# Halving the first two chunks of a gated-attention FFN kernel, and reordering its first weight loads

## The chip, the cores and the metric

The kernel runs on one core of one Trainium2 chip. The metric is device time in microseconds (us) of one execution. The time shown below is the median of three runs. The engines are TensorE (PE, with its weight loads PEld), VectorE (DVE), ScalarE (ACT), GpSimd (POOL) and SyncE (SP), which only issues transfers here.

## The reference

```python
x = L0_attn_x                                   # (4, 512, 512) f32
xn = layernorm(x)
# attention of one head, width 128
qkv = xn @ Wqkv + bqkv; q, k, v = split(qkv)
s = softmax(q @ k.T / sqrt(128)) @ v @ Wo + bo
# gated FFN, width 1792, ternary int32 weights with a scale per row
gate = xn @ (gate_t * gate_s[:, None]).T
up   = xn @ (up_t * up_s[:, None]).T
y = (silu(gate) * up) @ (down_t * down_s[:, None]).T
out = x + s * silu(y)
```

## The kernel before

All four batches (b = 0 to 3, 512 tokens each) go through one program. float32 operands are split into a float16 "hi" and a float16 "lo" part, and a product is a sum of two or three float16 matmuls. The FFN's 1792 columns are 14 chunks of 128. For a chunk, `gate_chunk(b, c)` on TensorE issues 8 gate and 8 up matmuls of 512 tokens. ScalarE then takes the tanh of the gate, VectorE makes `gate_act` and `hidden`, ScalarE rounds `hidden` to `hid_hi`, and GpSimd subtracts to get `hid_lo`. Chunks alternate between two pairs of PSUM banks: (2, 3) for even and (6, 7) for odd ones. A chunk's gate matmuls wait until VectorE has read the bank two chunks back.

Every engine has one instruction stream in an order written out by hand. It is strict: an instruction that waits holds up all behind it.

The start, for b = 0. Four tiles of 128 tokens of x are loaded, tile by tile (`load_x`). VectorE takes statistics (`first_stats`, `first_variance`) and gets the reciprocal root by a guess and three Newton rounds, each two tiny instructions (`first_newton(t, k)`, k = 0 to 5). `first_shift` finishes tiles 0 and 1. ScalarE applies the norm to tiles 0 and 1, VectorE to tiles 2 and 3 (`first_apply`). TensorE transposes a tile by four matmuls against the identity (`transpose_first_xn`). ScalarE copies a half (256 tokens, two tiles) as `xn_hi` in two instructions, and VectorE subtracts to get `xn_lo`, again two for a half. Before that TensorE runs warm-up matmuls on ones: `WARM_UP` gives how many before tile 0, before tile 1 and after tile 1.

Chunk 0 alone is done in two halves of 256 tokens (`first_chunk_hi(h)`, `first_chunk_lo(h)`), which start when all four tiles have been transposed. After it comes a matmul that sums squares of the gate and up scales over the partitions (`GU_NORM_BANK`). VectorE turns its result into `w_scale` and `hid_scale`, which `hidden` needs. ScalarE's first tanh waits for `scales_made` 2, which is `hid_scale`. ScalarE also squares Wqkv (in two parts), Wo and the bias. Three small matmuls (`NORM_BANK`, line 1113) sum these squares ahead of chunk 2, and from them follow the scales of `wqkv_hi` and `wqkv_lo`.

TensorE's order after that is chunks 2 and 3, `project_qk(0)`, chunk 4, `scores(0)`, chunks 5 to 7, `project_v(0)`, and so on. `scores(0)` waits until GpSimd has made the lo parts of q and k (`take_qkv_lo`, line 336). These follow two evacuations on ScalarE (lines 393 and 398) and two casts on VectorE (line 680). On GpSimd they stand behind `hid_lo` of chunk 3 (line 346), which needs `hid_hi` of chunk 3.

Transfers. The gate and up weights are int32 in memory and are cast to float16 by GpSimd's queue (q0), in 7 pairs of gate and up of 256 columns (`load_gate_up(k)`, pair k serves chunks 2k and 2k+1, semaphore `gu_loaded[k]`). Before, pairs 0 to 2 are issued once x tile 1 has landed. Pair c+3 follows `hid_lo` of chunk c, for c = 0 to 3. SyncE's queue (q1) carries all the rest: x of batch 0; once its last tile has landed Wqkv in two parts, Wo, x of batch 1, two row vectors broadcast to all partitions, x of batch 2, and the copy of x for the output.

Of the kernel before, what the change touches and what calls it, by code (L numbers as in the profile page):

```python
# [12 lines left out]
P = 128  # L13
# [11 lines left out]
def gated_attention_ffn(nc, x, wqkv, bqkv, wo, bo, gate_t, up_t, down_t, gate_s, up_s, down_s, out):  # L25
# [3 lines left out]
    TT = S // P  # L29
    HC = H // P  # L30
# [3 lines left out]
    HT = TT // 2  # L34
    WARM_UP = (24, 1, 1)
    LN_STEPS = 13
# [5 lines left out]
    WP = FF // PF  # L42
# [7 lines left out]
    with ExitStack() as ctx:  # L50
# [34 lines left out]
        gate_w = sb("gate_w", [P, HC, FF], F16)  # L85
        up_w = sb("up_w", [P, HC, FF], F16)
# [53 lines left out]

        xt_bank = lambda h, g: psum[:, ((0, 1), (6, 7))[h][g], :].rearrange("p (j s) -> p j s", j=2)
        first_part = lambda half, h, g: half[:, 0, 2 * g:2 * g + 2, bass.ts(h, HS)]
        wo_bank = lambda t: side_bank(t + 1)
        O_BANK = side_bank(0)
        Q_BANK, K_BANK, V_BANK = side_bank(1), side_bank(2), side_bank(3)
        NORM_BANK = psum[:, 0, 0:2]
        GU_NORM_BANK = psum[:, 4, 0:1]
        WARM_BANK = psum[:, 3, 0:P]
# [95 lines left out]
        def _(sp):  # L244
            def load_x(b):
                for t in range(TT):

                    if b == 2 and t == 0:
                        sp.wait_ge(xt_full, 2)
                    elif b > 2:  # L250
                        sp.wait_ge(xrows_lo_made, (b - 3) * TT + (t + 1))
                    sp.dma_start(x_sb(b)[:, t, :], x_tiles[b, t]).then_inc(x_loaded[b % 2][t], 16)  # L252
# [34 lines left out]
            load_x(0)  # L287
            sp.wait_ge(x_loaded[0][TT - 1], 16)
            for n in range(2):
                sp.dma_start(wqkv_sb[:, bass.ts(n, HC // 2)], wqkv_rows[:, bass.ts(n, HC // 2)]).then_inc(  # L290
                    wqkv_loaded[n], 16)
            sp.dma_start(wo_sb[:], wo).then_inc(wo_loaded, 16)
            load_x(1)
            sp.dma_start(bo_row[:], bo.to_broadcast([P, H])).then_inc(rows_loaded, 16)
# [14 lines left out]
        def _(pool):  # L309
# [7 lines left out]
            def load_gate_up(k):  # L317
                for w, rows in ((gate_w, gate_rows), (up_w, up_rows)):
                    pool.dma_start(w[:, :, bass.ts(k, PF)], rows[:, :, bass.ts(k, PF)]).then_inc(gu_loaded[k], 16)  # L319
# [29 lines left out]
            pool.wait_ge(x_loaded[0][1], 16)  # L349
            for k in range(3):  # L350
                load_gate_up(k)
            for b in range(B):
                for c in range(FC):
                    take_hidden_lo(b, c)
                    if b == 0 and c == 3:
                        take_qkv_lo(0, range(0, 2))
                    if b == 0 and c < 4:
                        load_gate_up(c + 3)
                    if b == 0 and c == 6:
# [18 lines left out]
        def _(act):  # L378
# [101 lines left out]
            square_wqkv(0)  # L480
            act.wait_ge(scales_made, 2)
            gate_tanh(0, 0)
# [93 lines left out]
        def _(dve):  # L576
# [197 lines left out]
            first_guess(1)  # L774
            for k in range(2):
                first_newton(0, k)
                first_newton(1, k)
            first_stats(2)
            for k in range(2, 4):
                first_newton(0, k)  # L780
                first_newton(1, k)
            first_variance(2)
            first_newton(0, 4)
            first_newton(1, 4)
            first_stats(3)
            first_newton(0, 5)
            first_newton(1, 5)
            first_negate(2)
            first_variance(3)
            first_shift(0)  # L790
            first_shift(1)
            first_guess(2)
            first_negate(3)
            first_newton(2, 0)
            first_guess(3)
            for k in range(1, 6):
# [146 lines left out]
        def _(pe):  # L943
# [128 lines left out]

            def first_chunk_hi(h):
                cols = bass.ts(h, HS)
                pe.wait_ge(gu_loaded[0], 32)
                for bank, w in ((gate_bank(0), gate_w), (up_bank(0), up_w)):
                    for j in range(HC):
                        pe.wait_ge(xhi_made, 2 * h + j // 2 + 1)
                        nc.tensor.matmul(bank[:, cols], w[:, j, 0:P], xn_hi[:, 0, j, cols], start=(j == 0), stop=False)

            def first_chunk_lo(h):
                cols = bass.ts(h, HS)
                for bank, w, full in ((gate_bank(0), gate_w, gate_full), (up_bank(0), up_w, up_full)):
                    for j in range(HC):
                        pe.wait_ge(xlo_made, 2 * h + j // 2 + 1)
                        last = nc.tensor.matmul(bank[:, cols], w[:, j, 0:P], xn_lo[:, 0, j, cols], start=False,
                                                stop=(j == HC - 1))
                    if h == 1:
                        last.then_inc(full, 1)
# [10 lines left out]
            transpose_first_xn(1)  # L1100
            warm_up(WARM_UP[2])
            transpose_first_xn(2)
            transpose_first_xn(3)
            first_chunk_hi(0)
            first_chunk_lo(0)
            first_chunk_hi(1)
            first_chunk_lo(1)
            pe.wait_ge(gu_square_made, 1)
            nc.tensor.matmul(GU_NORM_BANK, ones[:], square_parts[:, 2:3], start=True, stop=True).then_inc(gu_norm_full, 1)
            gate_chunk(0, 1)  # L1110
            pe.wait_ge(xlo_made, HC)
# [80 lines left out]
```

## Time and profile before

| | us |
|---|---|
| median of 3 runs | 372.77 |
| lowest and highest | 372.28, 373.88 |
| the profiled execution's own time | 372.91 |
| its span, first to last instruction | 371.1 |

| engine | busy us | share of the span |
|---|---|---|
| PE | 363.8 | 98% |
| DVE | 217.1 | 58% |
| ACT | 138.1 | 37% |
| POOL | 119.6 | 32% |

The busy share is a mean over stages with different limits. Idle time of TensorE is what can be won directly. Idle time of another engine tells where that engine is not the limit. The granted TensorE clock is 1.000 of full speed over the whole span.

### The profile page before, as it was taken

Reading aid. Unit: us, or ns where it says so; the run is one execution under the profiler, and the core shown is the slowest. Engines: PE = TensorE matmul, PEld = TensorE weight load, DVE = VectorE, ACT = ScalarE, POOL = GpSimd, SP = SyncE. Lnnn points to the kernel's source line nnn. Section 1 sums busy time; section 2 is a strip of 40 time slices with the busy share of each in tenths; the row PEclk is TensorE's granted clock in tenths of the full one; section 3 lists DMA queues with packets and bytes.
Section 4 is the critical chain, followed back from the end, with each engine's and each line's share of the span. In section 5 each row is a group of like instructions: output and inputs, shape, how many; then the busy total and the mean of one; then the engine's idle time right before and its main releaser. Section 6 shows DMA issues by size and latency. Waiting matters only on the chain.

```text
span 371.1 us, 5420 instructions
## 1 busy us (share of the span) xinstructions
PE 363.8 (98%) x2092; PEld 189.5 (51%) x2092; DVE 217.1 (58%) x455; ACT 138.1 (37%) x241; POOL 119.6 (32%) x113
## 2 busy tenths in 40 slices
PE   7989999999999999999999999999999999999996
PEld 7744464464474444644456444464447444444445
DVE  6678877766666654377657655334256665443336
ACT  2663665325116443333212744233211654334101
POOL 5066348837101234432600234433200123433100
PEclk9999999999999999999999999999999999999999
DMA  7999546950014444000014643000001450000011
GB/s 170 297 305 193 74 99 106 157 53 1 28 72 143 99 99 129 0 3 0 19 40 132 98 99 71 2 1 2 0 28 72 137 91 14 2 0 1 2 57 57
DMA packets 54585, 27.36 MB, mean 74 GB/s; under 512 B 39328, under 2 KB 48544, under 8 KB 54560
## 3 DMA queue, kind: packets, MB, share of 16 engines
q1 hardware_dynamic: 39504, 21.51, 22.3%
q0 software_dynamic: 14624, 5.51, 12.8%
q8 instruction: 16, 0.26, 0.3%
q10 hardware_dynamic: 432, 0.02, 0.1%
q14 instruction: 9, 0.07, 0.1%
HBM read 20.99 MB, written 4.19 MB: 68 GB/s over the span
## 4 chain that ended last, share of the span: by engine, by line
PE 93%; DMA 5%; POOL 1%; DVE 0%; issue 0%; SPq 0%; DVEq 0%
PE psum L946 56%; PE psum L1068 26%; DMA up_w<-in_up_t 4%; PE psum L963 4%; PE psum L968 2%; PE psum L1034 1%; PE psum L1033 1%; PE psum L1022 1%; PE psum L1017 1%; PE psum L1016 1%; PE psum L1036 1%; DMA x_both<-in_x 1%; POOL gate_w L319 0%; POOL up_w L319 0%; SPq L252 0%
## 5 line engine op out<-in xcount | busy, mean ns | idle before, releaser
L346 POOL TENSOR_TENSOR hid_lo<-hidden,hid_hi 128x512 f16<-128x512 f32 x56 | 65.5, 1169 | 208.1 <-ACT hid_hi L452 208.0
L1068 PE MATMUL psum<-down_w,hid_hi 128*128 128x512 f16 (+2 forms) x336 | 88.8, 308 | 0.0
L1068 PE MATMUL psum<-down_w,hid_lo 128*128 128x512 f16 (+2 forms) x336 | 88.4, 308 | 0.0
L946 PE MATMUL psum<-xn_hi,gate_w 128*128 128x512 f16 x220 | 83.4, 379 | 1.4 <-DMA up_w<-in_up_t 1.4
L946 PE MATMUL psum<-xn_hi,up_w 128*128 128x512 f16 x220 | 83.4, 379 | 0.0
L946 PE MATMUL psum<-xn_lo,up_w 128*128 128x512 f16 x220 | 83.4, 379 | 0.0
L946 PE MATMUL psum<-xn_lo,gate_w 128*128 128x512 f16 x220 | 83.4, 379 | 0.0
L452 ACT ACTIVATE hid_hi<-hidden 128x512 f16<-128x512 f32 x56 | 35.2, 629 | 94.5 <-DVE hidden L729 94.5
L723 DVE SCALAR_TENSOR_TENSOR gate_act<-gate_act,psum 128x512 f32<-128x512 f32 x56 | 38.4, 685 | 51.8 <-ACT gate_act L447 51.7
L729 DVE SCALAR_TENSOR_TENSOR hidden<-gate_act,hid_scale,psum 128x512 f32<-128x512 f32 x56 | 41.9, 748 | 10.6 <-PE psum L946 9.3
L447 ACT ACTIVATE gate_act<-psum,tanh_scale 128x512 f32<-128x512 f32 x56 | 38.1, 681 | 25.4 <-PE psum L946 22.7
L1068 PEld LDWEIGHTS psum<-down_w,hid_lo 128*128 128x128 f16 x336 | 32.9, 98 | 21.0
L1068 PEld LDWEIGHTS psum<-down_w,hid_hi 128*128 128x128 f16 x336 | 32.9, 98 | 20.9
L457 ACT ACTIVATE probs<-probs 128x512 f32<-128x512 f32 (+2 forms) x24 | 11.7, 488 | 75.2 <-DVE probs L738 75.2
L946 PEld LDWEIGHTS psum<-xn_hi,gate_w 128*128 128x128 f16 x220 | 21.6, 98 | 26.7 <-DMA up_w<-in_up_t 1.5
L946 PEld LDWEIGHTS psum<-xn_hi,up_w 128*128 128x128 f16 x220 | 21.5, 98 | 26.0
L946 PEld LDWEIGHTS psum<-xn_lo,up_w 128*128 128x128 f16 x220 | 21.5, 98 | 26.0
L738 DVE TENSOR_TENSOR probs<-psum,half_down_s 128x512 f32<-128x512 f32 (+2 forms) x24 | 12.3, 512 | 37.9 <-PE psum L1068 37.4
L946 PEld LDWEIGHTS psum<-xn_lo,gate_w 128*128 128x128 f16 x220 | 21.5, 98 | 24.6
L680 DVE CAST qkv_hi<-wqkv_sb 128x512 f16<-128x512 f32 x12 | 9.4, 781 | 22.5 <-ACT wqkv_sb L393 13.4
L336 POOL TENSOR_TENSOR qkv_lo<-wqkv_sb,qkv_hi 128x512 f16<-128x512 f32 x12 | 14.3, 1190 | 13.0 <-DVE qkv_hi L680 13.0
L705 DVE SCALAR_TENSOR_TENSOR probs_lo<-probs,probs_scale,probs_hi 128x512 f16<-128x512 f32 x16 | 12.3, 771 | 7.1 <-DVE probs_scale L697 4.9
(128 smaller groups left out, 396.2 us busy)
## 6 DMA issues: line engine op xcount, KB each, us to landing
x_both<-in_x SPq DMA_DIRECT2D x16, 256.0 KB, 6.0
x_out<-in_x SPq DMA_DIRECT2D x16, 256.0 KB, 3.4
out<-x_out SPq DMA_DIRECT2D x12, 256.0 KB, 2.0
gate_w<-in_gate_t POOLq DMA_DIRECT2D x7, 256.0 KB, 9.8
up_w<-in_up_t POOLq DMA_DIRECT2D x7, 256.0 KB, 11.1
down_w<-in_down_t POOLq DMA_DIRECT2D x4, 448.0 KB, 9.3
wqkv_sb<-in_wqkv SPq DMA_DIRECT2D x2, 384.0 KB, 6.3
out<-x_out SPq DMA_DIRECT2D x4, 128.0 KB, 1.7
```

What stands on the lines that cost most here:

```text
L336: nc.gpsimd.tensor_tensor(qkv_lo[:, n, :], qkv_f32[:, n, :], qkv_hi[:, n, :], ALU.subtract).then_inc(qkv_lo_made, 1)
L346: nc.gpsimd.tensor_tensor(hid_lo[:, c, :], hidden[:, c % 2, :], hid_hi[:, c, :], ALU.subtract).then_inc(lo_made, 1)
L447: nc.scalar.activation(gate_act[:, c % 2, :], gate_bank(c), ACT.Tanh, scale=tanh_scale[:, c:c + 1]).then_inc(gtanh_made, 1)
L452: nc.scalar.activation(hid_hi[:, c, :], hidden[:, c % 2, :], ACT.Copy).then_inc(hi_made, 1)
L457: nc.scalar.activation(y_tanh[:, n % 2, lo:hi], half_y[:, n % 2, lo:hi], ACT.Tanh).then_inc(ytanh_made, 1)
L705: nc.vector.scalar_tensor_tensor(out=probs_lo[:, t, :], in0=probs[:, t, :], scalar=probs_scale[:, t:t + 1], in1=probs_hi[:, t, :], op0=ALU ...
L723: nc.vector.scalar_tensor_tensor(out=gate_act[:, c % 2, :], in0=gate_act[:, c % 2, :], scalar=1.0, in1=gate_bank(c), op0=ALU.add, op1=ALU. ...
L729: nc.vector.scalar_tensor_tensor(out=hidden[:, c % 2, :], in0=gate_act[:, c % 2, :], scalar=hid_scale[:, c:c + 1], in1=up_bank(c), op0=ALU ...
L738: nc.vector.tensor_tensor(half_y[:, n % 2, lo:hi], down_bank(n, lo, hi), half_down_s[:, lo:hi], ALU.mult).then_inc(halfy_made, 1)
L946: last = nc.tensor.matmul(out, stationary, moving, start=(n == 0), stop=(n == len(terms) - 1))
L963: nc.tensor.matmul(bank, w[:, j, cols], xn_hi[:, b % 2, j, :], start=(j == 0 and w is wqkv_hi), stop=False)
L1068: last = nc.tensor.matmul(down_bank(n, lo, hi), half[:, c, bass.ts(t, P)], down_w[:, c, lo:hi], start=(c == 0 and half is hid_hi), stop=(c ...
```

## The change

Four things are changed, all at the start of the program. Chunk 1 is done in halves as chunk 0 was, and the hi products of the first half of both chunks stand ahead of the transposes of tiles 2 and 3. SyncE's Wqkv load waits for weight pair 0, its load of x of batch 1 waits for pair 1, and GpSimd issues two pairs at first and each later one behind `hid_lo` of chunk c as pair c+2, for c = 0 to 4. VectorE's Newton steps of tiles 0 and 1 run to the end before the statistics of tile 3. The first tanh waits for `scales_made` 1 (the tanh scale) alone. The bank of the second half's transposes and those of the two norm sums move to free the banks of chunk 1.

```diff
     HT = TT // 2
-    WARM_UP = (24, 1, 1)
+    WARM_UP = (22, 1, 3)
     LN_STEPS = 13
...
-        xt_bank = lambda h, g: psum[:, ((0, 1), (6, 7))[h][g], :].rearrange("p (j s) -> p j s", j=2)
+        xt_bank = lambda h, g: psum[:, ((0, 1), (4, 5))[h][g], :].rearrange("p (j s) -> p j s", j=2)
         first_part = lambda half, h, g: half[:, 0, 2 * g:2 * g + 2, bass.ts(h, HS)]
...
         Q_BANK, K_BANK, V_BANK = side_bank(1), side_bank(2), side_bank(3)
-        NORM_BANK = psum[:, 0, 0:2]
-        GU_NORM_BANK = psum[:, 4, 0:1]
+        NORM_BANK = psum[:, 1, 0:2]
+        GU_NORM_BANK = psum[:, 0, 0:1]
         WARM_BANK = psum[:, 3, 0:P]
...
             load_x(0)
-            sp.wait_ge(x_loaded[0][TT - 1], 16)
+
+            sp.wait_ge(gu_loaded[0], 32)
             for n in range(2):
...
             sp.dma_start(wo_sb[:], wo).then_inc(wo_loaded, 16)
+            sp.wait_ge(gu_loaded[1], 32)
             load_x(1)
...
             pool.wait_ge(x_loaded[0][1], 16)
-            for k in range(3):
+            for k in range(2):
                 load_gate_up(k)
...
                         take_qkv_lo(0, range(0, 2))
-                    if b == 0 and c < 4:
-                        load_gate_up(c + 3)
+                    if b == 0 and c + 2 < WP:
+                        load_gate_up(c + 2)
                     if b == 0 and c == 6:
...
             square_wqkv(0)
-            act.wait_ge(scales_made, 2)
+            act.wait_ge(scales_made, 1)
             gate_tanh(0, 0)
...
             first_guess(1)
-            for k in range(2):
+            for k in range(6):
                 first_newton(0, k)
                 first_newton(1, k)
-            first_stats(2)
-            for k in range(2, 4):
-                first_newton(0, k)
-                first_newton(1, k)
-            first_variance(2)
-            first_newton(0, 4)
-            first_newton(1, 4)
-            first_stats(3)
-            first_newton(0, 5)
-            first_newton(1, 5)
-            first_negate(2)
-            first_variance(3)
+                if k == 2:
+                    first_stats(2)
             first_shift(0)
             first_shift(1)
+            first_stats(3)
+            first_variance(2)
+            first_variance(3)
+            first_negate(2)
+            first_negate(3)
             first_guess(2)
-            first_negate(3)
+            first_guess(3)
             first_newton(2, 0)
-            first_guess(3)
             for k in range(1, 6):
...
-            def first_chunk_hi(h):
+            def first_chunk_hi(c, h):
                 cols = bass.ts(h, HS)
                 pe.wait_ge(gu_loaded[0], 32)
-                for bank, w in ((gate_bank(0), gate_w), (up_bank(0), up_w)):
+                for bank, w in ((gate_bank(c), gate_w), (up_bank(c), up_w)):
                     for j in range(HC):
                         pe.wait_ge(xhi_made, 2 * h + j // 2 + 1)
-                        nc.tensor.matmul(bank[:, cols], w[:, j, 0:P], xn_hi[:, 0, j, cols], start=(j == 0), stop=False)
-
-            def first_chunk_lo(h):
+                        nc.tensor.matmul(bank[:, cols], w[:, j, bass.ts(c, P)], xn_hi[:, 0, j, cols],
+                                         start=(j == 0), stop=False)
+
+            def first_chunk_lo(c, h):
                 cols = bass.ts(h, HS)
-                for bank, w, full in ((gate_bank(0), gate_w, gate_full), (up_bank(0), up_w, up_full)):
+                for bank, w, full in ((gate_bank(c), gate_w, gate_full), (up_bank(c), up_w, up_full)):
                     for j in range(HC):
                         pe.wait_ge(xlo_made, 2 * h + j // 2 + 1)
-                        last = nc.tensor.matmul(bank[:, cols], w[:, j, 0:P], xn_lo[:, 0, j, cols], start=False,
-                                                stop=(j == HC - 1))
+                        last = nc.tensor.matmul(bank[:, cols], w[:, j, bass.ts(c, P)], xn_lo[:, 0, j, cols],
+                                                start=False, stop=(j == HC - 1))
                     if h == 1:
...
             warm_up(WARM_UP[2])
+            first_chunk_hi(0, 0)
+            first_chunk_hi(1, 0)
             transpose_first_xn(2)
             transpose_first_xn(3)
-            first_chunk_hi(0)
-            first_chunk_lo(0)
-            first_chunk_hi(1)
-            first_chunk_lo(1)
+            first_chunk_lo(0, 0)
+            first_chunk_lo(1, 0)
+            first_chunk_hi(0, 1)
+            first_chunk_lo(0, 1)
             pe.wait_ge(gu_square_made, 1)
             nc.tensor.matmul(GU_NORM_BANK, ones[:], square_parts[:, 2:3], start=True, stop=True).then_inc(gu_norm_full, 1)
-            gate_chunk(0, 1)
+            first_chunk_hi(1, 1)
+            first_chunk_lo(1, 1)
             pe.wait_ge(xlo_made, HC)
```

## Rows read from the trace of the kernel before

**Rows 1.** Who TensorE waited for over the whole span: total us, times, longest.
```profile
PE psum L946 <- DMA up_w<-in_up_t: 1.4, 1, 1.4
```

**Rows 2.** TensorE in order of time: start us, us, operation, [idle before <-releaser].
```profile
1.14 6.98 PE L1093 MATMUL psum<-ones 128*128 128x128 f32 x48 [1.14 <-POOL ones L311]
9.16 0.63 PE L952 MATMUL psum<-identity,x_both 128*128 128x128 f32 x4 [1.05 <-ACT x_both L381]
9.63 0.39 PE L1093 MATMUL psum<-ones 128*128 128x128 f32 x2
9.85 0.60 PE L952 MATMUL psum<-identity,x_both 128*128 128x128 f32 x4
...
11.88 0.61 PE L1079 MATMUL psum<-xn_hi,gate_w 128*128 128x256 f16 x4 [0.19 <-DMA up_w<-in_up_t]
...
15.38 0.28 PE L1109 MATMUL psum<-square_parts,ones 128*128 128x1 f32 x2
...
21.19 0.39 PE L946 MATMUL psum<-xn_hi,gate_w 128*128 128x512 f16 x1 [1.40 <-DMA up_w<-in_up_t]
```

**Rows 3.** VectorE in order of time, 0 to 34 us.
```profile
5.34 0.34 DVE L647 SCALAR_TENSOR_TENSOR rs_u<-rs_y,var_eps 128x1 f32<-128x1 f32 x2
5.59 0.28 DVE L651 SCALAR_TENSOR_TENSOR rs_y<-rs_u,rs_y 128x1 f32<-128x1 f32 x2
5.79 0.69 DVE L624 BATCH_NORM_STATS2 stats<-x_both 128x6 f32<-128x512 f32 x1
...
8.05 0.19 DVE L656 SCALAR_TENSOR_TENSOR shift<-mean_var,rstd 128x1 f32<-128x1 f32 x2
...
10.44 0.55 DVE L662 TENSOR_SCALAR x_both<-x_both,mean_var,rstd 128x512 f32<-128x512 f32 x1
...
16.27 0.23 DVE L812 TENSOR_SCALAR hid_scale<-gu_scale,w_scale 128x14 f32<-128x14 f32 x1
17.33 0.69 DVE L723 SCALAR_TENSOR_TENSOR gate_act<-gate_act,psum 128x512 f32<-128x512 f32 x1 [0.83 <-ACT gate_act L447]
```

**Rows 4.** ScalarE in order of time, 0 to 34 us.
```profile
8.21 1.52 ACT L381 ACTIVATE x_both<-x_both,shift,rstd 128x512 f32<-128x512 f32 x2 [2.02 <-DVE shift L656]
10.49 1.08 ACT L387 ACTIVATE xn_hi<-psum 128x512 f16<-128x512 f32 x2 [0.76 <-PE psum L952]
...
16.54 0.69 ACT L447 ACTIVATE gate_act<-psum,tanh_scale 128x512 f32<-128x512 f32 x1 [2.71 <-DVE hid_scale L812]
...
18.84 0.63 ACT L452 ACTIVATE hid_hi<-hidden 128x512 f16<-128x512 f32 x1
```

**Rows 5.** All engines in order of time, 30 to 46 us.
```profile
31.71 0.63 ACT L452 ACTIVATE hid_hi<-hidden 128x512 f16<-128x512 f32 x1 [3.77 <-DVE hidden L729]
...
32.42 1.15 POOL L346 TENSOR_TENSOR hid_lo<-hidden,hid_hi 128x512 f16<-128x512 f32 x1 [2.33 <-ACT hid_hi L452]
...
33.49 0.69 ACT L398 ACTIVATE wqkv_sb<-psum,bias 128x512 f32<-128x512 f32 x1
...
33.93 1.15 POOL L336 TENSOR_TENSOR qkv_lo<-wqkv_sb,qkv_hi 128x512 f16<-128x512 f32 x1 [0.36 <-DVE qkv_hi L680]
...
34.21 1.16 DVE L680 CAST qkv_hi<-wqkv_sb 128x512 f16<-128x512 f32 x1 [0.35 <-ACT wqkv_sb L398]
...
35.45 1.16 POOL L336 TENSOR_TENSOR qkv_lo<-wqkv_sb,qkv_hi 128x512 f16<-128x512 f32 x1 [0.36 <-DVE qkv_hi L680]
...
36.74 0.38 PE L946 MATMUL psum<-qkv_hi 128*128 128x512 f16 x1
```

**Rows 6.** Weight queue's packets in 30:31 us; issues of transfers, last number us to landing.
```profile
q0 software_dynamic: 394, 0.20, 144.8%
...
wo_sb<-in_wo SPq DMA_DIRECT2D x1, 256.0 KB, 7.6
...
up_w<-in_up_t POOLq DMA_DIRECT2D x1, 256.0 KB, 11.2
...
up_w<-in_up_t POOLq DMA_DIRECT2D x1, 256.0 KB, 5.3
```

## The prediction, made before the changed kernel was run

> **What bounds the kernel now.** I read three views: who TensorE waited for, TensorE's work in order of time at the start, and then the other engines over the same stretch. In the list of waits the reader is to see how little there is: one wait of 1.4 us for weights [rows 1]. The three others are the brackets of 1.14, 1.05 and 0.19 us [rows 2]. After chunk 2 starts at 21.19, TensorE never waits again. So only two things can move the end: the time at which chunk 2 starts, and a new wait later on. The second view holds the first one: tile 0's transposes begin at 9.16, the first chunk at 11.88 behind pair 0 of the weights, the norm matmul at 15.38 ends the halves of chunk 0, and chunk 2 waits 1.40 us for pair 1 [rows 2]. The third view is the one on which I decide. The scores start at 36.74, and the last instruction that they need, GpSimd's second subtraction, ran from 35.45 to 36.61 [rows 5]. TensorE was just not waiting there, with about 0.1 us to spare. An earlier TensorE wins nothing unless this chain over ScalarE, VectorE and GpSimd comes earlier too.
>
> **The norm chain and the transposes.** In the old order a pair of Newton steps for tiles 0 and 1 takes 0.25 us where k is even and 0.20 where k is odd (5.34, 5.59, 5.79) [rows 3]. At 5.79 came tile 2's statistics, which hold VectorE 0.60 us, and then the third pair, to 6.64; the change swaps these two, and they still end at 6.64. Then follow pairs of 0.20, 0.25 and 0.20, and the shift starts at 7.29 where it started at 8.05. That is 0.76 earlier. ScalarE's norm started 0.16 behind the shift and took 1.52 for both tiles [rows 4]: now 7.45 to 8.97. Tile 0's transposes began 0.95 after ScalarE (8.21 to 9.16) and four take 0.47 (9.16 to 9.63) [rows 2, 4]: 8.40 to 8.87. One warm-up (0.22) leads to tile 1 at 9.09, whose transposes end at 9.69. The copies of xn_hi start 0.04 later and take 1.08 for both [rows 4]: the second is there at 10.81. Three warm-ups fill TensorE's wait. VectorE has the same instructions as before up to tile 3's norm, which ended at 10.99 [rows 3], so tiles 2 and 3 stay at about 11.0.
>
> **Pair 0 of the weights.** It landed at about 11.83, sharing the rings with Wqkv. Now Wqkv isn't issued until it has landed. A pair issued with nothing beside it landed its second half 5.3 us after the issue [rows 6]; that half is issued at about 5.3 here, so 10.6 is its late bound. I take 10.4. This is not late: the first two hi products can start at 10.5, and the rest at 10.85 behind the second copy.
>
> **TensorE up to chunk 2.** 32 half-width matmuls took 11.88 to 15.38, that is 0.109 each [rows 2]. From 10.85: 14 of them (1.53), eight transposes at 0.11 (0.88), 16 lo products (1.74), 16 for the second half of chunk 0 (1.74). The scale norm's matmul starts at 16.75, where it was 15.38: 1.37 later. The second half of chunk 1 ends at 18.65. ScalarE's squares ended at about 18.85 before, 2.3 after its first tanh at 16.54 [rows 4]. The tanh now waits for its gate bank (full at 16.5) instead of hid_scale, and so starts at the same time. The squares hold the norm sums to about 18.95, and chunk 2 can start at 19.6. Pair 1, with only pair 0 ahead of it and Wqkv not yet flowing, lands between 13 and 16. TensorE is 1.6 us ahead here.
>
> **Where the 1.6 us go.** hid_scale started 0.89 after the norm's matmul [rows 2, 3], so it now runs 17.64 to 17.87, and the gate product of chunk 0 starts at 17.90 where it started at 17.33, released by the tanh [rows 3]. The tanh is no longer the last link, but the chain is 0.57 later. The finished hidden goes to ScalarE's hid_hi (18.84 before, with ScalarE free just then [rows 4]; 19.41 now), then to the tanh of chunk 1, to VectorE's norm roots, to the splits of Wqkv, and VectorE works nearly without a gap from there to the end of chunk 3's hidden. So hid_hi of chunk 3 moves from 31.71 to 32.28 [rows 5], and GpSimd's hid_lo of chunk 3 from 32.42 to 32.99, ending at 34.14. What follows in the queue there is exactly what scores need. TensorE delivers q and k 1.6 us earlier, and nothing takes them earlier.
>
> **The two casts.** In the trace a cast that begins at 34.21 while GpSimd is subtracting (33.93 to 35.08) lasts 1.16 us and ends 0.29 after GpSimd [rows 5]. So it stood behind GpSimd. In the new order both evacuations are done by 34.12 (ScalarE starts the first at 32.82, right behind hid_hi). Both casts are ready when GpSimd ends hid_lo at 34.14: the first ends at 34.43, GpSimd's first subtraction starts at 34.50, and the second cast gets in ahead of it or beside it. The gap of 0.36 between the two subtractions goes. Bounds: with no overlap lost the second ends at 34.50 + 2.31 = 36.81; if the old pattern only shifts it is 36.61 + 0.57 = 37.18. If the cast holds GpSimd up for its own length of about 0.3, it is 37.1. I take 36.95, nearest to the middle. The scores then start at 37.0 instead of 36.74, after a wait of about 2 us: **0.26 us later**.
>
> The Trainium skill (SBUF — State Buffer, Who interferes with whom) says that a VectorE cast in its two-port mode and a GpSimd operation exclude each other, and whichever issues first blocks the other fully. The 1.16 us cast agrees. By that rule the second cast would hold GpSimd up, and the scores would start at about 37.1, 0.4 us later than before.
>
> **Costed at nothing.** The half-width form of chunk 1 costs 3.50 against 3.45 for the full one. The banks move for free. Pair 2 is issued behind hid_lo of chunk 0, at about 21.2 to 22.8, instead of at 7.5. Its late bound is the 11.2 us that the fourth pair's second half took beside the full traffic [rows 6]: 33.2. Chunk 4 would like it at 31.6 and needs it by 37.0 - 3.45 = 33.5. I take 30, since the queue has been empty and moves 394 packets a us alone [rows 6], of 1024 for the pair. What is queued on SyncE behind the wait for pair 1 (x of batch 1) is issued at 13 to 16 and wanted at 28. One more pair of issues on GpSimd falls behind chunk 4's hid_lo, where it is idle.
>
> **Sum.** The profiled execution, 372.91, becomes 373.2. It stood 0.14 above the median, so I predict 373.0 for the median. After the scores everything shifts together.
>
> **The rivals.**
> - *The gain is kept* (0.12). Either hid_scale isn't the last link, or GpSimd's chain comes earlier. For it speaks that the old gap of 1.40 us surely goes; against it, the 0.1 us at the scores [rows 5]. If all of TensorE's lead counted: 371.2. With the chain merely unshifted: 36.3 for the scores, so 372.3.
> - *Pair 0 is as late as before* (0.07). Then the halves start at 11.88, the norm's matmul at about 18.0, and the chain shifts by 1.8: scores at 38.1 to 38.4, 374.3. For it: casting loads start slowly. Against: the 5.3 us row.
> - *Wqkv and Wo late* (0.06). Issued from 10.45, Wo at 11.4; with 7.6 us [rows 6] it lands at 19.0, the squares end at 19.9, and the chain shifts by 1.0 in place of 0.57: 373.5.
> - *Pair 2 holds chunk 4 up* (0.06), on the other side. It decides from a landing after 33.5; each us beyond costs one. At one and a half times the 11.2 us it lands at 38.8, and the kernel takes 378.
> - *TensorE's clock falls* (0.03) in the wait of 2 us before the scores. The first warm-ups ran slower, as at the lower of the two levels (1.2 GHz), though the granted clock reads 1.000: 48 took 6.98 us, where two take 0.22 later [rows 2]. A fresh start costs 1.7 us: 374.7. Against it: after idling 1.05 and 1.40 us it kept its pace.
>
> The Trainium skill (TensorE: Matmul & The Clock Gate, Part 1) says the array falls back to half rate after idling. In this trace no idle stretch after the start was followed by it.
>
> **How the numbers follow.** My own case, a shift of -0.2 to +0.8, has 0.62, and the rest 0.04 is for what I don't see. A measurement can tell about 0.5%, 1.9 us. Faster beyond it needs the whole lead and more: 0.04. Slower: the pair 2 case and the tails of the clock and pair 0 cases, 0.07. Same: 0.89. The range goes from most of the kept gain to the pair 0 case: 371.7 to 374.3.
>
> **What would show it.** The shift of tile 0 at 7.3; first chunk products before 11; the norm's matmul near 16.8; chunk 2 near 19.6 without a wait for weights; hid_hi of chunk 0 at 19.4; TensorE idle some 2 us before the scores, released by GpSimd's line 336. It is wrong if the scores start before 36.4, if chunk 4 waits for weights, or if a new wait stands behind the scores.

## The result and the profile after

| | before | changed |
|---|---|---|
| median, 22 runs each on one chip | 372.3 us | 373.59 us |
| lowest to highest | 371.94 to 375.0 | 373.15 to 374.18 |
| the profiled execution (its span) | 372.91 (371.1) | 373.51 (371.7) |

The ratio of changed to before is 1.0023, with a 95% interval of 1.0013 to 1.0034. By it the change costs 0.23%, 0.86 us. The two medians lie further apart, 1.29 us (0.35%). The ratio takes in all runs, as a mean does (the means lie 0.83 us apart), and the kernel before has a tail of late executions: 7 of its 22 runs lie above 372.9, up to 375.0. A usual execution of the changed kernel therefore takes about 1.3 us more than a usual one of before, and the tail takes back a part of that in the ratio. Either figure is inside the 0.5% that I called "the same", but it is a loss. I had predicted 373.0 with 371.7 to 374.3 around it.

Who TensorE waited for in the changed kernel (total us, times, longest):

```profile
PE psum L942 <- POOL qkv_lo L338: 1.6, 1, 1.6
PE psum L1090 <- POOL ones L313: 1.1, 1, 1.1
PE psum L948 <- ACT x_both L383: 0.7, 1, 0.7
PE psum L1113 <- ACT qkv_hi L490: 0.2, 1, 0.2
```

The wait of 1.4 us for weights [rows 1] is gone, and one of 1.6 us for GpSimd stands in its place. TensorE, VectorE and ScalarE at the start, in order of time, one fence for each, to set beside [rows 2 to 4]:

```profile
8.47 0.63 PE L948 MATMUL psum<-identity,x_both 128*128 128x128 f32 x4 [0.68 <-ACT x_both L383]
...
9.16 0.60 PE L948 MATMUL psum<-identity,x_both 128*128 128x128 f32 x4
...
10.54 0.79 PE L1075 MATMUL psum<-xn_hi,gate_w 128*128 128x256 f16 x4
...
16.84 0.28 PE L1108 MATMUL psum<-square_parts,ones 128*128 128x1 f32 x2
...
19.13 0.35 PE L1113 MATMUL psum<-square_parts,ones 128*128 128x2 f32 x2 [0.23 <-ACT qkv_hi L490]
...
19.79 0.38 PE L942 MATMUL psum<-xn_hi,gate_w 128*128 128x512 f16 x1
```

```profile
7.33 0.28 DVE L658 SCALAR_TENSOR_TENSOR shift<-mean_var,rstd 128x1 f32<-128x1 f32 x2
...
17.73 0.23 DVE L808 TENSOR_SCALAR hid_scale<-gu_scale,w_scale 128x14 f32<-128x14 f32 x1
18.00 0.69 DVE L725 SCALAR_TENSOR_TENSOR gate_act<-gate_act,psum 128x512 f32<-128x512 f32 x1
```

```profile
7.51 1.52 ACT L383 ACTIVATE x_both<-x_both,shift,rstd 128x512 f32<-128x512 f32 x2 [1.31 <-DVE shift L658]
9.80 1.08 ACT L389 ACTIVATE xn_hi<-psum 128x512 f16<-128x512 f32 x2 [0.76 <-PE psum L948]
...
16.67 0.69 ACT L449 ACTIVATE gate_act<-psum,tanh_scale 128x512 f32<-128x512 f32 x1 [0.78 <-PE psum L1083]
...
19.51 0.63 ACT L454 ACTIVATE hid_hi<-hidden 128x512 f16<-128x512 f32 x1 [0.53 <-DVE hidden L731]
```

Each engine's first step of the halves is where the prediction had it: the shift at 7.33 (7.29), tile 0's transposes at 8.47 (8.40), first products at 10.54 (10.5), norm matmul 16.84 (16.75), hid_scale 17.73 (17.64), the gate product 18.00 (17.90), hid_hi of chunk 0 19.51 (19.41), chunk 2 at 19.79 (19.6). Pair 0 came in time. Its two transfers were issued at 4.44 and 5.36; their size and us to landing:

```profile
gate_w<-in_gate_t POOLq DMA_DIRECT2D x1, 256.0 KB, 4.2
up_w<-in_up_t POOLq DMA_DIRECT2D x1, 256.0 KB, 5.0
```

The stretch ahead of the scores, all engines, to set beside [rows 5]:

```profile
32.39 0.63 ACT L454 ACTIVATE hid_hi<-hidden 128x512 f16<-128x512 f32 x1 [3.77 <-DVE hidden L731]
...
33.10 1.15 POOL L348 TENSOR_TENSOR hid_lo<-hidden,hid_hi 128x512 f16<-128x512 f32 x1 [2.35 <-ACT hid_hi L454]
...
33.63 1.25 DVE L682 CAST qkv_hi<-wqkv_sb 128x512 f16<-128x512 f32 x2 [0.57 <-ACT wqkv_sb L395]
...
34.62 2.38 POOL L338 TENSOR_TENSOR qkv_lo<-wqkv_sb,qkv_hi 128x512 f16<-128x512 f32 x2 [0.36 <-DVE qkv_hi L682]
...
34.80 1.11 DVE L611 TENSOR_TENSOR rs_t<-rs_y 128x4 f32<-128x4 f32 x1
...
37.05 0.39 PE L942 MATMUL psum<-qkv_hi 128*128 128x512 f16 x1 [1.56 <-POOL qkv_lo L338]
```

The two subtractions run back to back, and the scores start at 37.05 (predicted 37.0).

**A second new wait stands 35 us later.** Everything should have shifted together after the scores. It doesn't. In the changed kernel SyncE issues the transposes of batch 1's rows so:

```profile
54.79 2.37 SPq L261 DMA_TRANSPOSE xn_hi<-xn_rows_hi  x1
...
63.77 1.36 SPq L261 DMA_TRANSPOSE xn_hi<-xn_rows_hi  x1
```

and the last of them has this row among the transfers:

```profile
xn_hi<-xn_rows_hi SPq DMA_TRANSPOSE x1, 8.0
```

TensorE reaches the product that takes it too early (its first down product is shown below it):

```profile
71.47 0.38 PE L942 MATMUL psum<-xn_lo,up_w 128*128 128x512 f16 x1
71.94 1.02 PE L959 MATMUL psum<-xn_hi,wqkv_hi 128*128 128x512 f16 x4
...
86.70 0.38 PE L1064 MATMUL psum<-down_w,hid_hi 128*128 128x512 f16 x1
```

The first of these issues took 2.37 us. In the kernel before it was:

```profile
54.41 1.27 SPq L261 DMA_TRANSPOSE xn_hi<-xn_rows_hi  x1
```

Everything behind it on SyncE's queue is about 1.1 us later from there. The last transpose, issued at 62.28 and landed 5.6 us later in before, is now issued at 63.77 beside the loads of the down weights and lands 8.0 us later, at 71.8. The last up product starts at 71.47 and steps of this kind are 0.22 apart, so the next could have started at 71.69; it started at 71.94, a loss of 0.25 us. What made the issue long is not shown, and it is no mark of the changed kernel. Of the 14 traces taken of all kernels, 11 have one long issue (1.89 to 2.49 us) among these transposes, the second trace of the kernel before too (2.02 us, at 60.39). In each of the 11 one packet of the instruction queue (0.02 MB) ran on the DMA engines during that issue. The other three (the first trace of before, and the experiments with the loads alone and with the statistics late on the kernel before) have no such packet between 52 and 68 us.

### The profile page after: what moved, and what is told of

It reads as the page before. It is cut to its first block, busy times and chain, and to the rows that moved or that the text cites. A ratio compares the mean times of both kernels' runs of the same rounds, so it can differ in the third digit from the quotient of the medians.

```text
span 371.7 us, 5454 instructions
## 1 busy us (share of the span) xinstructions
PE 364.4 (98%) x2108; PEld 191.0 (51%) x2108; DVE 217.9 (59%) x455; ACT 137.8 (37%) x241; POOL 119.7 (32%) x113
## 4 chain that ended last, share of the span: by engine, by line
PE 91%; DVE 5%; ACT 1%; DMA 1%; issue 1%; POOL 1%; DVEq 0%; ACTq 0%
PE psum L942 53%; PE psum L1064 26%; PE psum L959 3%; PE psum L964 1%; PE psum L1012 1%; PE psum L1030 1%; PE psum L1029 1%; PE psum L1018 1%; PE psum L1032 1%; PE psum L1013 1%; DVE hidden L731 1%; PE psum L1075 1%; DMA x_both<-in_x 1%; DVE gate_act L725 1%; PE psum L1083 1%
## 5 line engine op out<-in xcount | busy, mean ns | idle before, releaser
L942 PE MATMUL psum<-xn_hi,up_w 128*128 128x512 f16 x216 | 81.9, 379 | 0.0
L942 PE MATMUL psum<-xn_lo,up_w 128*128 128x512 f16 x216 | 81.9, 379 | 0.0
L942 PE MATMUL psum<-xn_lo,gate_w 128*128 128x512 f16 x216 | 81.9, 379 | 0.0
L942 PE MATMUL psum<-xn_hi,gate_w 128*128 128x512 f16 x216 | 81.9, 379 | 0.0
L731 DVE SCALAR_TENSOR_TENSOR hidden<-gate_act,hid_scale,psum 128x512 f32<-128x512 f32 x56 | 41.9, 748 | 10.5 <-PE psum L942 9.3
```

The costliest lines, as they stand in the source:

```text
L731: nc.vector.scalar_tensor_tensor(out=hidden[:, c % 2, :], in0=gate_act[:, c % 2, :], scalar=hid_scale[:, c:c + 1], in1=up_bank(c), op0=ALU ...
L942: last = nc.tensor.matmul(out, stationary, moving, start=(n == 0), stop=(n == len(terms) - 1))
```

## The experiments

Times are medians over 11 or 12 runs unless a number stands with them; the kernel before ran beside each at 372.25 to 372.4. As above, the ratios take in the late executions and the medians don't, so the two can differ by up to 0.15%.

**Before, again.** The kernel before unchanged, for a second trace of it.

> The kernel before again, unchanged, for a second profile. The profiled execution of before took 372.91 us where the median of many runs is 372.3, and in it pair 1 of the weights landed late. If that execution was a late one, this one shows pair 1 in time, no wait in front of chunk 2, and the scores at about 36.1 behind the casts with a short wait, so that the 0.9 us measured between the kernels is there at the scores. If not, it shows the same 1.40 us wait and the scores at 36.74.

It took 372.27 us (one run), and its trace differs from the one that the prediction was made on. Waits of TensorE, then its work at the start, then ScalarE's hid_hi of chunk 0 and the stretch ahead of the scores and the first of the down products:

```profile
PE psum L1093 <- POOL ones L311: 1.1, 1, 1.1
PE psum L946 <- POOL qkv_lo L336: 1.0, 1, 1.0
PE psum L952 <- ACT x_both L381: 0.2, 1, 0.2
```

```profile
11.58 0.60 PE L1079 MATMUL psum<-xn_hi,gate_w 128*128 128x256 f16 x4
...
15.08 0.28 PE L1109 MATMUL psum<-square_parts,ones 128*128 128x1 f32 x2
...
19.35 0.38 PE L946 MATMUL psum<-xn_hi,gate_w 128*128 128x512 f16 x1
```

```profile
18.53 0.63 ACT L452 ACTIVATE hid_hi<-hidden 128x512 f16<-128x512 f32 x1
...
32.12 1.15 POOL L346 TENSOR_TENSOR hid_lo<-hidden,hid_hi 128x512 f16<-128x512 f32 x1 [2.35 <-ACT hid_hi L452]
...
33.64 2.38 POOL L336 TENSOR_TENSOR qkv_lo<-wqkv_sb,qkv_hi 128x512 f16<-128x512 f32 x2 [0.36 <-DVE qkv_hi L680]
...
36.08 0.39 PE L946 MATMUL psum<-qkv_hi 128*128 128x512 f16 x1 [1.03 <-POOL qkv_lo L336]
...
85.48 0.38 PE L1068 MATMUL psum<-down_w,hid_hi 128*128 128x512 f16 x1
```

Here pair 1 was in time. Chunk 2 started at 19.35 and not at 21.19 [rows 2], and still the scores started only 0.66 earlier, at 36.08, after a wait of 1.0 us for GpSimd. So the kernel before is held by the same chain as the changed one. The execution that I read (372.91, where the runs lie at 372.3) had lost a little more in the weights than the chain had to spare: that is why it showed only 0.1 us of room and a cast that ran alone. Its 1.40 us wait hid the other wait. The starts in the three traces, in us:

| | before, first trace | before, again | changed |
|---|---|---|---|
| hid_hi of chunk 0 | 18.84 | 18.53 | 19.51 |
| chunk 2 | 21.19 | 19.35 | 19.79 |
| scores | 36.74 | 36.08 | 37.05 |
| down products | 86.13 | 85.48 | 86.70 |
| the execution | 372.91 | 372.27 | 373.51 |

Against the second trace, whose time (372.27) is close to the median, TensorE in the changed kernel has no lead at all: it starts chunk 2 0.44 later. The chain (hid_hi of chunk 0) is 0.98 later and the scores 0.97. With the 0.25 us at the late transpose that makes the 1.22 us at the down products, and the executions are 1.24 apart, the medians 1.29. These two are the whole loss that the traces show.

**The changed kernel, again.**

> The changed kernel again, unchanged. The waits of the first profile are its own if this one shows them too: about 1.6 us in front of the scores, behind GpSimd's second subtraction, and the scores within 0.3 us of 37.05.

One run of 374.68 us. TensorE at the start:

```profile
11.61 0.61 PE L1075 MATMUL psum<-xn_hi,gate_w 128*128 128x256 f16 x4 [0.95 <-DMA up_w<-in_up_t]
...
17.73 0.28 PE L1108 MATMUL psum<-square_parts,ones 128*128 128x1 f32 x2
```

Pair 0 was late in this execution: first products 1.07 later, norm matmul 0.89 later, scores at 37.93, 0.88 later. I had expected 37.05 within 0.3, and missed. The wait of 1.55 us for GpSimd in front of the scores is there again, and so is the one at the late transpose:

```profile
PE psum L959 <- DMA xn_hi<-xn_rows_hi: 0.4, 1, 0.4
```

A late pair 0 reaches the scores nearly one for one, and it happens with the new order of the loads too. This is the mechanism of my rival "pair 0 is as late as before", in some executions only. This one took longer than any of the 22 above (at most 374.18).

**The norm's matmul early.** ScalarE squares the product of the gate and up scales ahead of the second xn_hi copy (its lines are not shown), and the matmul goes up in TensorE's order:

```diff
             first_chunk_lo(0, 0)
+            pe.wait_ge(gu_square_made, 1)
+            nc.tensor.matmul(GU_NORM_BANK, ...)
             first_chunk_lo(1, 0)
             first_chunk_hi(0, 1)
             first_chunk_lo(0, 1)
-            pe.wait_ge(gu_square_made, 1)
-            nc.tensor.matmul(GU_NORM_BANK, ...)
```

> The changed kernel, with the scale norm's matmul moved from behind chunk 0's halves to behind the first lo products (and its square on ScalarE between the two pairs of xn_hi copies). Theory 1 (the norm's matmul at 16.84 makes hid_scale the last link, and through it GpSimd's queue and the scores): the matmul starts near 14.2, hid_scale near 16.1, the gate product of chunk 0 follows the tanh at about 17.4 instead of 18.00, ScalarE's hid_hi of chunk 0 starts near 19.0 instead of 19.51, and the scores start 0.5 us earlier, near 36.55; the time falls by about 0.5 us against the changed kernel. Rival (the scores are held by something else, such as the casts or the two evacuations): the scores stay at 37.05 and the time stays.

373.01 us, ratio to before 1.0002 (0.9984 to 1.002): 0.58 less than the changed kernel. In its profiled execution pair 0 was late (first products at 11.21). VectorE:

```profile
16.43 0.23 DVE L808 TENSOR_SCALAR hid_scale<-gu_scale,w_scale 128x14 f32<-128x14 f32 x1
18.09 0.69 DVE L725 SCALAR_TENSOR_TENSOR gate_act<-gate_act,psum 128x512 f32<-128x512 f32 x1 [1.43 <-ACT gate_act L449]
```

Hid_scale is early, at 16.43, and the gate product now waits for the tanh, that is, for TensorE's full bank. The scores start at 37.14, where I had expected 36.55 with pair 0 in time. Between first products and scores lie 25.93 us, against 26.51 in the changed kernel's first trace and 26.32 in its second, where pair 0 was late too. So hid_scale was the last link in the changed kernel. It cost 0.58 us by the medians and 0.4 to 0.6 by the traces; behind it stands chunk 0 itself, finished late.

**Chunk 0 first.** The halves stay, but chunk 1 runs behind chunk 0:

```diff
             first_chunk_hi(0, 0)
-            first_chunk_hi(1, 0)
             transpose_first_xn(2)
             transpose_first_xn(3)
             first_chunk_lo(0, 0)
-            first_chunk_lo(1, 0)
             first_chunk_hi(0, 1)
             first_chunk_lo(0, 1)
             pe.wait_ge(gu_square_made, 1)
             nc.tensor.matmul(GU_NORM_BANK, ...)
+            first_chunk_hi(1, 0)
+            first_chunk_lo(1, 0)
             first_chunk_hi(1, 1)
```

> The changed kernel with the 32 half-width products of chunk 1 all behind those of chunk 0, so that only the first hi products of chunk 0 stand ahead of the transposes of tiles 2 and 3. Theory 1 (what costs is that chunk 0 finishes later because chunk 1 is interleaved with it): the norm's matmul starts near 15.3 instead of 16.84 and chunk 0's gate is full near 15; hid_hi of chunk 0 is then held by the squares of Wqkv, whose parts land at 15 to 16.6, and starts near 18.4; the scores start at about 36.0 with a wait of at most 0.8 us, and the time falls by 1.0 to 1.3 us to that of the kernel before. Rival (the halves or the order of the loads cost by themselves): the time stays over 0.7 us above the kernel before.

372.47 us, ratio 0.9996 (0.9987 to 1.0006). The loss is gone: 1.12 less than the changed kernel. TensorE, with pair 0 late in this execution too:

```profile
11.55 0.61 PE L1075 MATMUL psum<-xn_hi,gate_w 128*128 128x256 f16 x4 [1.22 <-DMA up_w<-in_up_t]
...
16.18 0.28 PE L1106 MATMUL psum<-square_parts,ones 128*128 128x1 f32 x2
```

```profile
36.60 0.39 PE L942 MATMUL psum<-qkv_hi 128*128 128x512 f16 x1 [0.49 <-POOL qkv_lo L338]
```

Even with first products 1.01 later than in the changed kernel, the norm matmul comes 0.66 earlier and the scores 0.45 earlier. The cost of the change is that 16 products of chunk 1, 1.74 us of work, stand ahead of the end of chunk 0 and of the norm's matmul. This kernel keeps all the rest of the change (the order of the loads, the Newton steps, the tanh's wait, the banks, chunk 1 in halves), and together these neither cost nor won anything that the runs can tell; no run takes the Newton steps or the tanh's wait by themselves.

**The loads alone, and the halves with the old loads.** The SyncE and GpSimd parts of the diff alone on the kernel before; and the changed kernel with those parts undone.

```diff
-            sp.wait_ge(x_loaded[0][TT - 1], 16)
+            sp.wait_ge(gu_loaded[0], 32)
...
+            sp.wait_ge(gu_loaded[1], 32)
             load_x(1)
...
-            for k in range(3):
+            for k in range(2):
                 load_gate_up(k)
...
-                    if b == 0 and c < 4:
-                        load_gate_up(c + 3)
+                    if b == 0 and c + 2 < WP:
+                        load_gate_up(c + 2)
```

> The kernel before, with only the order of the transfers changed (two weight pairs at first, Wqkv behind pair 0, x of batch 1 behind pair 1, each later pair one chunk later). Theory 1: the wait of 1.40 us for pair 1 goes and the first products start at 11.7 instead of 11.88, but the scores follow GpSimd's chain, which shifts by at most -0.2, and by up to -0.3 more since both casts are then ready together. Scores between 36.2 and 36.5 instead of 36.74, the time 0.2 to 0.5 us below the kernel before, not 1.4. Rival (the weights' wait is worth what it shows): the time falls by over 1 us. The halves and not the loads are then what costs 0.5 us or more in the changed kernel.

> The changed kernel with the transfers ordered as before (three weight pairs at first, Wqkv after x tile 3, x of batch 1 without a wait). Theory 1: pair 0 lands near 11.8 again, so the first products start there, the norm's matmul goes from 16.84 to about 18.0, and the chain to the scores shifts by the same 1.15 us: scores at 38.2, the time 1.1 us above the changed kernel. Rival (the order of the loads is what costs, by pair 2 or by the queue of SyncE): the time falls to that of the kernel before or below.

The loads alone: 372.15 us, ratio 0.9999 (0.9991 to 1.0008), neutral, where I had expected 0.2 to 0.5 us less; the scores start at 36.00, near the 36.08 of the second trace of before. In its profile chunk 4 waited for pair 2, which was issued at 21.05 and took 11.1 us to land, and that cost nothing, since the scores waited 0.2 us behind it all the same:

```profile
PE psum L947 <- DMA up_w<-in_up_t: 0.6, 1, 0.6
PE psum L947 <- POOL qkv_lo L337: 0.2, 1, 0.2
```

The halves with the old loads: 373.82 us, 1.0039 (1.0023 to 1.0055), 0.23 above the changed kernel where I expected 1.1. Pair 0 landed at 11.2 there and the scores started at 37.58, 0.53 later. If the new order of the loads helps the halves, it is by bringing the first products 0.7 us earlier (10.54 against 11.26); since that landing moves by 1 us between executions, two single traces don't settle it, and the intervals of the two ratios overlap.

**Statistics after the splits.** VectorE's statistics of batch 1 stand ahead of the casts that the scores need; here they go behind:

```diff
-            layernorm_stats(1)
             gate_chunk(0, 3)
-            layernorm_variance(1)
             take_qkv_hi(0, 0)
             take_qkv_hi(0, 1)
+            layernorm_stats(1)
+            layernorm_variance(1)
```

> The changed kernel, with VectorE's statistics of batch 1 (2.4 us) moved from ahead of chunk 3's products to behind the casts of q and k. Theory 1: GpSimd's hid_lo of chunk 3 and the splits of q and k come about 2 us earlier, the scores follow chunk 4 without a wait at about 35.3 instead of 37.05, so the lead that the change gives TensorE is kept there. How much reaches the end depends on the transposes of batch 1's xn_hi, which landed at 71.8 in the changed kernel: if they come earlier by as much, the time falls by 1.7 us, if they stay, by about 0. Rival (the scores are held by TensorE's own q and k or by the evacuations): a wait of over 1 us stays in front of the scores.

> The kernel before, with the same move of the statistics of batch 1 behind the casts. Theory 1: TensorE had no wait in front of the scores there, only a chain that ended 0.1 us ahead of it, so the move alone gives nothing: the scores stay at 36.74 and the time within 0.2 us of the kernel before. Rival (the move is good by itself, whatever TensorE's lead): the time falls by over 0.5 us.

On the changed kernel: 373.47 us, ratio 1.0018 (1.0006 to 1.0031). The scores start at 35.51 without a wait, 1.54 earlier, and the time stays. The waits show where it went:

```profile
PE psum L1012 <- POOL qkv_lo L338: 0.8, 1, 0.8
PE psum L959 <- DMA xn_hi<-xn_rows_hi: 0.4, 1, 0.4
```

The product with v now waits for its own half on GpSimd (L1012), the output projection has gaps of 0.26 and 0.20 us after it, and 0.4 goes at the late transpose (L959). On the kernel before: 373.14 us, ratio 1.0014 (0.9994 to 1.0034), with the same 0.8 us at the product with v and scores at 34.93; its runs scatter from 372.37 to 375.35, and no gain shows. I had expected the scores to stay at 36.74, from the reading that TensorE set them there. That they moved to 1.15 us ahead of the second trace's 36.08 is the second sign that the kernel before is bound by the chain.

**The down weights later.** The first three loads go two chunks later and the fourth one chunk later, away from the transposes:

```diff
-                    if b == 0 and 7 <= c < 7 + B:
-                        load_down(c - 7)
+                    if b == 0 and 9 <= c < 12:
+                        load_down(c - 9)
+                    if b == 0 and c == 11:
+                        load_down(3)
```

> The changed kernel, with the down weights' four transfers moved from behind hid_lo of chunks 7, 8, 9 and 10 to behind those of chunks 9, 10, 11 and 11. In the changed kernel the last transpose of batch 1's xn_hi was issued at 63.77, beside the first down weights, landed 8.0 us later at 71.8, and TensorE started project_qk(1) at 71.94, 0.25 us late. Theory 2 (the down weights slow that transpose, and this is the second wait): it lands by about 67, the 0.25 us go, and the time falls by 0.25 us. Rival (the transposes are late for another reason, or the 0.25 us are a record missing from the trace): the time stays. If the moved weights come too late for down_group at 86.7, a new wait shows there.

The last transpose's row, to set beside the 8.0 us above:

```profile
xn_hi<-xn_rows_hi SPq DMA_TRANSPOSE x1, 2.4
```

The wait for it is gone from the trace, and the down products start at 86.44 where they start at 86.70 in the changed kernel. The median is 373.49 (7 runs), ratio 1.0022 (0.9997 to 1.0046): a gain of 0.1 to 0.3 us lies below what the runs can tell.

**All moves together.** Statistics late and down weights late, and v taken earlier:

```diff
                     if b == 0 and c == 7:
-                        take_qkv_lo(0, range(2, 3))
...
+                    if b == 0 and c == 7:
+                        take_qkv_lo(0, range(2, 3))
                     take_hidden_lo(b, c)
...
-            take_hidden_hi(0, 7)
             evacuate_v(0)
+            take_hidden_hi(0, 7)
```

These three on the kernel before with the new loads; with the norm early on the changed kernel; and on the kernel with chunk 0 first.

> The kernel before with the order of the transfers changed, and the same moves of the statistics, of v and of the down weights, without the halves of chunk 1 and without the new order of the norm chain. Theory: the loads' order gives TensorE the same 1.4 us, since chunk 2 then follows at about 19.5; the time is within 0.2 us of the kernel with the halves and the same moves. Rival (the halves are what gives the lead): it is 1 us slower than that one.

> The changed kernel with the norm's matmul early, the statistics of batch 1 behind the casts, the down weights late, and v's evacuation and its subtraction on GpSimd ahead of hid_hi and hid_lo of chunk 7. The statistics' move alone won 1.5 us at the scores (35.51) and lost 0.95 us at the product with v, behind GpSimd's split of v, and 0.5 us at project_qk(1), behind the transposes. Theory: with both gone the lead reaches the down products, and the time is 1.2 to 1.5 us below the changed kernel, or 0.3 to 0.6 below the kernel before. Rival (VectorE is full from 23 to 57 us, so whatever is moved, the lead is lost to the next thing that VectorE is late with): the time is within 0.5 us of the changed kernel.

> The kernel with chunk 0 ahead of chunk 1, and with the three moves (statistics of batch 1 behind the casts, v ahead of hid_hi and hid_lo of chunk 7, down weights late). Theory: nothing holds the scores or the product with v, TensorE waits only at its start, and the time is that of the kernel before with the same moves and loads, 371.6, within 0.3 us, since the chunk 2 start is near 19.4 in both. Rival (the hi products ahead of tiles 2 and 3 give a lead of their own): it is 0.5 us or more faster.

| | us | ratio to before (95%) | scores at | down products at |
|---|---|---|---|---|
| before + loads + moves | 371.61 | 0.9981 (0.997 to 0.9993) | 34.95 | 84.34 |
| changed + norm early + moves | 372.16 | 0.9992 (0.9983 to 1.0) | 35.98 | 85.37 |
| chunk 0 first + moves | 371.87 | 0.9973 (0.9954 to 0.9991) | 36.06 | 85.45 |

TensorE's waits in the first of them are this one row, from the very start:

```profile
PE psum L1097 <- POOL ones L312: 1.1, 1, 1.1
```

It beats both kernels: its ratio is 0.9981 where the changed kernel's is 1.0023, and its median lies 2.0 us below that one's. So does chunk 0 first with the moves beat them; the two can't be told apart. The changed kernel gains 1.43 us by the moves and the early norm, as expected, and stays the slowest of the three. I had expected the kernel before with the moves to be within 0.2 us of it; it is 0.55 faster, so the halves give no lead of their own. No version in which the halves run interleaved was faster than before beyond its interval.

## Why the prediction was right, and which terms were off

**Right: the chain that decides.** The chain over hid_scale, hid_hi, VectorE and GpSimd is later, and the scores wait for GpSimd (1.56 us, where I had about 2). Undoing either link (norm early, chunk 0 first) gives back 0.58 and 1.12 us. The clock rival never came: the granted clock reads 1.000 over the span (2.4 GHz, the upper of its two levels), and the products behind the 1.56 us wait keep their pace of 0.22 us. Pair 2's up half, issued at 22.11, landed 7.7 us later at 29.8 (predicted 30), and chunk 4 had no wait. Wqkv and Wo came in time; ScalarE's last square (of the bias) held the norm sums by 0.23 us. One reading of VectorE was wrong and cost nothing: tile 3's norm ended at 11.35 and not at 11.0, and its transposes, at 12.47, did not wait for it.

**Right: the casts, within 0.1 us.** Predicted was 36.95 for the end of the second subtraction. The first one started at 34.62, 0.12 later than I had it, and the two took 2.38, to 37.00. The gap between the subtractions closed, and the second cast held GpSimd up by less than 0.1 us: the two casts ended at 34.88, and GpSimd's two subtractions took 2.38 together where the two rows of before add up to 2.31. The scores at 37.05 are also within 0.05 of the 37.1 that came from the Trainium skill (SBUF — State Buffer, Who interferes with whom). The rows don't bear out its sum, in which a cast holds GpSimd up for 0.3 us. The same section of the Trainium skill says that a VectorE instruction with two inputs in SBUF (the on-chip memory that both engines read) contends with a GpSimd instruction that reads SBUF. The trace agrees: VectorE's 128x4 operation at 34.80 (L611), which squares a number in SBUF and starts beside GpSimd's subtraction, took 1.11 us, where the same line takes 0.15 us a little later (37.91).

**Wrong: "TensorE is 1.6 us ahead" and "0.1 us to spare".** Both were read from one execution in which pair 1 was late. In a usual one TensorE already waits 1.03 us for the chain, and the changed kernel's TensorE is 0.44 later at chunk 2 and not 1.6 earlier. There was no lead to lose; a later chain costs its full length.

**Mis-sized: "0.26 us later".** The term came out of two parts, 0.57 for the chain less 0.31, most of it (37.18 to 36.95) for the gap between the subtractions. Both rested on the same late execution. In the second trace of before the subtractions already run back to back (33.64, 2.38 us), so no gap could be gained, and hid_hi of chunk 0 stands at 18.53, so the chain is 0.98 later. The term should have been +0.97 at the scores.

**Luck in the total.** My 373.0 was the median of three runs, 372.77, and 0.23 of shift. The medians of 22 runs give a shift of 1.29, more than five times that, and outside the -0.2 to +0.8 that I called my own case; the 0.86 of the ratio is outside it too. The total came out only 0.6 low because the median of three was 0.47 above that of 22 (372.3). From 372.3 the same sum gives 372.5, 1.1 us low.

**Failed: "after the scores everything shifts together".** SyncE's queue of transposes was 1.1 us later, and a transpose ran beside the down weights: 0.25 us in the trace. I had listed "a new wait behind the scores" as what would make the prediction wrong, and had not looked for where one could stand. In the first trace of before the last transpose landed at 67.9, 3.5 us ahead of TensorE's product with it at 71.36; the late issue and the longer landing beside the down weights used up all of that. In the second trace of before it was issued at 62.45 and landed 6.1 us later, 2.2 us ahead of the product at 70.71. Against that one the longer landing, 8.0 us, is nearly the whole difference.

**Open.** How often the kernel before runs into its late executions, and whether the late pair 1 of its first trace is what makes them. What made the issue of 2.37 us long. Whether the down weights' delay is worth its 0.26 us.

## What to carry to other kernels

A wait in one profile can hide a second one of nearly its length behind it: where the runs scatter, take a second trace before a chain is called "just in time", and place the profiled execution among the runs first. When work of two chunks is interleaved to fill one engine, price what the first chunk's consumers lose by its later end, not only what the engine gains. And a chain that is made faster (statistics late) can give nothing, as here, until the next two things that its engines make late (v's half and the last transpose) are moved too.

## What the runs showed of the hardware

- The last DMA transpose of batch 1's xn_hi took 2.4 us to land with the down weights' casting loads moved away, and 5.6, 6.1 and 8.0 us beside them (before twice, and changed).
- The first pair of weights landed at different times in executions of kernels with the same loads: first products at 10.54, 11.61, 11.21 and 11.55.
- A VectorE operation on 128x4 numbers with both inputs in SBUF took 1.11 us when it fell in GpSimd's subtraction and 0.15 us at 37.91, behind it.
- In the kernel before the casting queue moved 394 packets a us alone (30 to 31 us) and 124 to 140 a us beside SyncE's queue (12 to 24 us), which then got 122 to 138.
- The issue of a DMA transpose took about 1.27 us on SyncE as a rule, and 1.89 to 2.49 us once in each of 11 traces, each time with a packet of the instruction queue in it.
